# Attention across the batch rows: value sums by TensorE with block-diagonal shares, in place of spread shares, VectorE products and GpSimd adds

### What is the reference?

```python
def _L3_attn_ref(src, in_proj_weight, in_proj_bias, out_proj_weight, out_proj_bias):
    h, d = (16, 64)
    s, b, f = src.shape                                  # 4, 512, 128
    qkv = jnp.einsum('sbf,pf->sbp', src, in_proj_weight) + in_proj_bias
    q, k, v = jnp.split(qkv, 3, axis=-1)                 # each 4 x 512 x 1024
    # to heads: (b * h) x s x d
    attn = jax.nn.softmax(jnp.einsum('nsd,ntd->nst', q / np.sqrt(d), k), axis=-1)
    out = jnp.einsum('nst,ntd->nsd', attn, v)            # 4 rows by 4 rows, for each token and head
    out = out @ out_proj_weight.T + out_proj_bias        # after the heads are merged again
...
x = _layernorm(x + _L3_attn_ref(x, ...), axis=-1)
x = _layernorm(x + _L3_xattn_ref(x, ctx_1024, ctx_1024, ...), axis=-1)
x = _layernorm(x + _L3_ffn_ref(x, ...), axis=-1)
```

### What does the change do?

Tokens of `xT` are stored tile by tile, so that 4 rows x 32 tokens lie side by side. V is made token-major: the tokens are the stationary operand and 512 features of `in_w` move. A pass goes over all 16 heads of a tile (8 pairs), so there are 4 softmax passes with 128 x 512 elements in place of 8. The shares are turned once per tile (`turn_p`), and for each pair VectorE multiplies them with a 32 x 32 identity (`expand`) into block-diagonal weights of 128 keys by 128 queries for each head and group of 32 tokens. TensorE multiplies v with these weights (`value`, 8 matmuls a pair, whose 64 columns of v are the stationary operand), and ScalarE moves the sum out with the bias of v (`lift`). `spread`, `weigh` and `add` are gone. The order of tasks is new, and the memset of `q_stack` on GpSimd writes 4-byte elements and waits for other semaphores.

```diff
+        xT_flat = xT[:].rearrange("p u n -> p (u n)")
+        xT_tiles = xT_flat.rearrange("p (c u n) -> p c u n", c=QT, u=B)
+        xT_groups = xT_flat.rearrange("p (r u m) -> p r u m", u=B, m=32)
...
+        same_token = k_parts[:].rearrange("p a n -> p (a n)").bitcast(F32)[:, 0:32]
...
+                        if grouped:
+                            nc.scalar.copy(xT_groups[:, :, u, :], psE[:, u % 2, :].rearrange("p (r m) -> p r m", m=32))\
+                                .then_inc(x_free, 1)
+                        else:
+                            nc.scalar.copy(xT[:, u, :], psE[:, u % 2, :]).then_inc(x_free, 1)
...
+        def x_tile_unit(u):
+            return xT_tiles[:, :, u, :]
...
+            def pair(n):
+                return divmod(n, 8)
+
+            last = 8 * QT
+            for b in range(-13, last + 6):
+                f = b + 10
+                if b % 8 == 7 and 0 <= b + 1 < last:
+                    put("turn_p", (b + 1) // 8)
+                if 0 <= b < last:
+                    put("expand", *pair(b))
+                if b % 8 == 6 and 0 <= b + 2 < last:
+                    put("shift", (b + 2) // 8)
+                    put("exp", (b + 2) // 8)
+                if 0 <= f + 1 < last:
+                    put("product", *pair(f + 1))
+                if 0 <= b - 1 < last:
+                    put("value", *pair(b - 1))
+                    put("lift", *pair(b - 1))
+                if 0 <= f + 3 < last:
+                    put("q", *pair(f + 3))
+                    put("k", *pair(f + 3))
+                if 0 <= b + 4 < last:
+                    put("v", *pair(b + 4))
+                if 0 <= b - 3 < last:
+                    put("out", *pair(b - 3))
+                if 0 <= f < last:
+                    put("score", *pair(f))
+                if b % 8 == 6 and 0 <= b + 2 < last:
+                    put("share", (b + 2) // 8)
+                if b >= 10 and b % 8 in (2, 3, 4, 5):
+                    put(("outT", "turn", "norm", "back")[b % 8 - 2], b // 8 - 1)
             return order
...
+            p3 = flat_q[:, 4096:5120].rearrange("p (r n) -> p r n", r=2)
             k3 = ring[:, 0:4096].rearrange("p (j s n) -> p j s n", j=8, s=B)
-            v3 = probs[:].rearrange("p a h s -> p (a h s)").rearrange("p (j t n) -> p j t n", j=8, t=B)
+            v3 = probs[:].rearrange("p a h s -> p (a h s)").rearrange("p (g f) -> p g f", g=4)
             products = [work[:].rearrange("p a (t n) -> p a t n", t=B), hid[:].rearrange("p a (t n) -> p a t n", t=B)]
-            weighed = [yt[:].rearrange("p s t n -> p s t n"), hres[:].rearrange("p s t n -> p s t n")]
-            summed = [o_raw[:].rearrange("p (s n) -> p s n", s=B), ot[:].rearrange("p s n -> p s n"),
-                      oT[:].rearrange("p (s n) -> p s n", s=B)]
+            own_keys = [half_of[:].rearrange("p s t d -> p (s t d)")[:, a:a + 1024] for half_of in (yt, hres) for a in (0, 1024)]
...
 
                     pe.wait_ge(loads3, 16 * 4)
                     for item in order:
-                        task, i = item[0:2]
-                        if task in ("q", "k", "v"):
-                            j = 4 * (i % 2) + item[2]
+                        task, c = item[0:2]
+                        if task in ("q", "k"):
                             out, full = bank_e(*item)
-                            at = "qkv".index(task) * LP + j * P
-                            c = i // 2
-                            nc.tensor.matmul(out, in_w[:, at:at + P], xT[:, :, c * P:(c + 1) * P], start=True,
+                            at = "qk".index(task) * LP + item[2] * P
+                            nc.tensor.matmul(out, in_w[:, at:at + P], xT_flat[:, c * S:(c + 1) * S], start=True,
                                              stop=True).then_inc(full, 1)
+                        elif task == "v":
+                            part, g = divmod(item[2], G3)
+                            out, full = bank_e(*item)
+                            at = 2 * LP + part * 512
+                            nc.tensor.matmul(out, xT_flat[:, (c * G3 + g) * P:(c * G3 + g + 1) * P], in_w[:, at:at + 512],
+                                             start=True, stop=True).then_inc(full, 1)
                         elif task == "score":
-                            n, j = 4 * i + item[2], item[2]
+                            n, j = 8 * c + item[2], item[2]
                             if j == 0:
-                                since(pe, shifted, i)
+                                since(pe, shifted, c)
                             pe.wait_ge(multiplied, n + 1)
                             for s in range(B):
                                 last = nc.tensor.matmul(psA[32 * s:32 * s + 32, :], sum_heads[:, 32 * j:32 * j + 32],
-                                                        products[n % 2][:, s, :, :], start=j == 0, stop=j == 3,
-                                                        tile_position=(0, 32 * s))
+                                                        products[n % 2][:, s],
+                                                        start=j == 0, stop=j == 7, tile_position=(0, 32 * s))
                             last.then_inc(scored, 1)
-                        elif task == "spread":
-                            n, j = 4 * i + item[2], item[2]
-                            pe.wait_ge(shared, i + 1)
-                            since(pe, weighted, n)
-                            for s in range(B):
-                                last = nc.tensor.matmul(psM[:, s, :], spread_heads[32 * s:32 * s + 32, j * P:(j + 1) * P],
-                                                        p3[32 * s:32 * s + 32, i % 2, :, :], start=True, stop=True,
-                                                        tile_position=(32 * s, 0))
-                            last.then_inc(spread, 1)
+                        elif task == "turn_p":
+                            pe.wait_ge(shared, c + 1)
+                            since(pe, expanded, 8 * (c - 1))
+                            turn(pe, psM[:, c % 2, :], p3[:, c % 2, :].rearrange("p (g n) -> p g n", g=G3))\
+                                .then_inc(turned_p, 1)
+                        elif task == "value":
+                            n, j = 8 * c + item[2], item[2]
+                            pe.wait_ge(expanded, n + 1)
+                            wait_freed(pe, "v", c, G3 * (j // 4) + G3 - 1)
+                            since(pe, lifted, n - 1)
+                            weights = own_keys[n % 4].rearrange("p (h g n) -> p h g n", h=2, g=G3)
+                            for g in range(G3):
+                                for h in range(2):
+                                    at = (2 * j + h) * LD
+                                    last = nc.tensor.matmul(psM[LD * h:LD * h + LD, 2 + n % 2, g * P:(g + 1) * P],
+                                                            v3[:, g, at:at + LD], weights[:, h, g, :], start=True,
+                                                            stop=True, tile_position=(0, LD * h))
+                            last.then_inc(valued, 1)
                         elif task == "out":
-                            n, j = 4 * i + item[2], 4 * (i % 2) + item[2]
-                            pe.wait_ge(added, n + 1)
+                            n, j = 8 * c + item[2], item[2]
+                            pe.wait_ge(lifted, n + 1)
                             if j == 0:
-                                since(pe, out_taken, i // 2)
+                                since(pe, out_taken, c)
                             nc.tensor.matmul(psB[:, :], out_w[:, j, :], summed[n % 3], start=j == 0, stop=j == 7)\
                                 .then_inc(projected, 1)
                         elif task == "turn":
-                            pe.wait_ge(out_taken, i + 1)
+                            pe.wait_ge(out_taken, c + 1)
                             out, full = bank_e(*item)
                             turn(pe, out, outT3.rearrange("p (s n) -> p s n", s=B)).then_inc(full, 1)
                         elif task == "back":
-                            pe.wait_ge(normed, i + 1)
+                            pe.wait_ge(normed, c + 1)
                             out, full = bank_e(*item)
-                            turn(pe, out, xt[:, :, i, :]).then_inc(full, 1)
+                            turn(pe, out, xt[:, :, c, :]).then_inc(full, 1)
 
                 @block.scalar
                 def _(act):
                     for item in order:
-                        task, i = item[0:2]
-                        if task in ("q", "k", "v"):
-                            n, j = 4 * (i - 2) + item[2], 4 * (i % 2) + item[2]
+                        task, c = item[0:2]
+                        if task in ("q", "k"):
+                            j = item[2]
                             src, free = wait_full(act, *item)
-                            if i >= 2:
```

(140 more changed lines are left out.)

11 lines of the change are left out of this document (4 added, 7 removed).

### Where does the old version spend its time?

The page is one execution under the profiler, slowest core; times in us unless marked ns, Lnnn a source line. Parts: engine busy times, 40 slices in busy tenths (PEclk is TensorE's granted clock), DMA queues, the critical chain, the costliest instruction groups (busy, mean ns, idle before and its releaser), DMA issues. The chain is left out here.

```text
span 2618.1 us, 43597 instructions
## 1 busy us (share of the span) xinstructions
PE 2092.9 (80%) x15027; PEld 1041.6 (40%) x15046; DVE 1541.3 (59%) x3259; ACT 1146.3 (44%) x2217; POOL 760.6 (29%) x943
## 2 busy tenths in 40 slices
PE   5799999987899998759999898856778776894373
PEld 1133455443333344635544443436722222342252
DVE  5678666567978733456665554343567775437124
ACT  1377766542377753214655667512332221260131
POOL 4111121124401110432121121134317666114653
PEclk8699999898799998777998999867978886985565
DMA  4400111100201000621110101026700000200354
GB/s 144 178 26 26 37 32 38 28 16 6 56 26 31 15 25 4 208 82 38 38 33 20 27 13 34 14 79 227 271 0 1 1 1 5 53 3 30 107 159 135
DMA packets 135671, 148.45 MB, mean 57 GB/s; under 512 B 29905, under 2 KB 120465, under 8 KB 134174
## 3 DMA queue, kind: packets, MB, share of 16 engines
q1 hardware_dynamic: 97374, 100.77, 12.9%
q10 hardware_dynamic: 30272, 28.79, 3.4%
q0 software_dynamic: 7808, 16.10, 1.8%
HBM read 72.61 MB, written 26.99 MB: 38 GB/s over the span
## 5 line engine op out<-in xcount | busy, mean ns | idle before, releaser
L1546 DVE TENSOR_REDUCE maxima<-psM 128x2 f32<-128x1024 f32 (+4 forms) x640 | 678.4, 1082 | 348.4 <-PE psM L1217 135.6
L1410 ACT ACTIVATE probs<-psE 128x512 f32<-128x512 f32 (+2 forms) x1248 | 698.9, 584 | 398.8 <-PE psE L1240 186.4
L1240 PE MATMUL psE<-q_stack,k_stack 53*128 53x512 bf16 (+3 forms) x1152 | 372.3, 360 | 43.8 <-ACT probs L1410 33.8
L1217 PE MATMUL psM<-k_stack,q_stack 51*128 51x512 bf16 (+3 forms) x1280 | 352.1, 350 | 9.4 <-DVE maxima L1546 6.0
L1694 POOL TENSOR_SCALAR pool_t<-mean_var 128x4 f32<-128x4 f32 x60 | 15.0, 249 | 655.6 <-DVE mean_var L1471 651.9
L1240 PEld LDWEIGHTS psE<-q_stack,k_stack 53*128 53x128 bf16 x1152 | 98.0, 94 | 244.2 <-ACT probs L1410 158.1
L2245 POOL DMA_INDIRECT by_token<-probs,y_slot x148 | 141.7, 957 | 145.6 <-DVEq L2189 124.9
L1217 PEld LDWEIGHTS psM<-k_stack,q_stack 51*128 51x128 bf16 x1280 | 101.7, 97 | 164.6 <-issue 88.0
L2021 ACT COPY probs<-psE 128x128 f32<-128x128 f32 x148 | 39.2, 265 | 286.3 <-PE psE L1950 95.0
L1147 PE MATMUL psM<-masks_bf,ident_bf 64*128 64x128 bf16 (+2 forms) x832 | 154.6, 268 | 5.0 <-DMA k_stack<-k_parts 4.9
L1260 PE MATMUL psB<-probs,values 128*32 128x256 f32 (+3 forms) x1728 | 155.6, 432 | 1.4 <-ACT probs L1410 0.9
(11 more groups left out here) (475 smaller groups left out, 3844.0 us busy)
## 6 DMA issues: line engine op xcount, KB each, us to landing
q_stack<-q_parts SPq DMA_DIRECT2D x432, 64.0 KB
values<-experts_dram SPq DMA_DIRECT2D x40, 514.0 KB
values<-experts_dram SPq DMA_DIRECT2D x79, 128.5 KB, 2.1
k_stack<-k_parts SPq DMA_DIRECT2D x156, 64.0 KB
hid<-experts_dram SPq DMA_DIRECT2D x15, 514.0 KB
work<-experts_dram SPq DMA_DIRECT2D x15, 514.0 KB
sorted<-hid ACTq DMA_DIRECT2D x7, 1024.0 KB, 10.7
c_values<-sorted ACTq DMA_DIRECT2D x78, 65.0 KB
```

Source lines behind the costliest of these rows:

```text
L1217: out, len(heads), keys, lo, max_mask(c, t), lambda i, to, start, stop: nc.tensor.matmul(to, q_stack[lo:lo + R_MAX, job.a % Q_SLOTS, pair_ ...
L1240: lambda h, to, start, stop: nc.tensor.matmul(to, ks[lo:lo + R_END, pairs[h], k * P:k * P + c.kn], q_stack[lo:lo + R_END, job.a % Q_SLOTS, ...
L1410: nc.scalar.activation(probs[0:c.kn, m % 2, heads[0]:heads[-1] + 1, q0:S], psE[0:c.kn, n % 2, 0:len(heads) * (S - q0)].rearrange("p (h q) ...
L1546: nc.vector.tensor_reduce(top, psM[:, at:at + len(banks), 0:per * keys].rearrange("p b (h k) -> p b h k", h=per), AX_X, ALU.max, negate=Tr ...
```

### How long did it take before?

| what | value |
|---|---|
| time, median of 3 runs | 2604.16 us |
| lowest and highest run | 2599.05 and 2606.44 us |
| span of the profiled execution | 2618.1 us |
| TensorE busy | 2092.9 us (80%) |
| VectorE busy | 1541.3 us (59%) |
| ScalarE busy | 1146.3 us (44%) |
| GpSimd busy | 760.6 us (29%) |
| first q matmul of the stage to its last copy into `xT` | 1911.0 to 2213.2 us |

### Faster or slower?

The kernel now needs 3.2% less time.

| | before | after |
|---|---|---|
| time, median | 2601.61 us | 2513.59 us |
| lowest and highest | 2598.94 and 2606.44 us | 2505.09 and 2522.71 us |
| ratio, 95% interval | | 0.968 [0.9633, 0.9727] |
| span of the profiled execution | 2618.1 us | 2520.9 us |
| first q matmul of the stage to its last copy into `xT` | 302.2 us | 218.2 us |

The kernel is 88 us faster by the medians, and the stage alone is 84 us shorter (302.2 - 218.2). The stage is therefore what is compared from here on.

What follows compares the result with a forecast made beforehand. TensorE was expected to become the limit at 6.6 us a pair: 211 us for 32 pairs, about 247 us with first products, softmax gaps and tail. That made 53 us less, 2550 us, range 2505 to 2590.

Steps and rivals of the forecast that it cites:

- the loop that the change was to break: Attention stage before: VectorE's weighted product and TensorE's spread wait on each other over one PSUM bank set, over 7 us a pair.
- The loop between spread and weighed product sets the step, over 7 us a pair.: Stage before: this mutual wait, not either engine alone, was said to set each pair's step at over 7 us.
- TensorE becomes the limit, VectorE needs about 4.5 us a step.: Stage after: VectorE, with a 1.15 us expansion replacing the 2.29 us product, needs about 4.5 us; TensorE 6.0 to 7.0.
- The value sums take up to 2.4 us a pair, a step 6.6 us.: TensorE after: 16 value records bounded at 2.4 us from a turn's four at 0.60; whole step say 6.6 us.
- Less if the two column halves overlap: Caveat on TensorE's value sums: below the 2.4 us bound if the column halves overlap; no separate size given.
- The GpSimd memset leaves the end, and GpSimd no longer slows VectorE.: Kernel end and stage: the memset no longer sits at the end and GpSimd stops slowing VectorE; no separate size given.
- TensorE at its lower clock ends slower.: Stage after: short matmuls and waits keep the clock near half, step nears 10.5 us, kernel 2650 us; slower overall 0.07.

### Why the prediction came out as it did

The forecast was 2550 us, 53 us less; measured were 2513.59 us, 88 us less than before. The direction held, and the time lay in the range, near its lower end; the gain was 1.7 times the one forecast, since the stage came out at 218 us and not at about 247. That the direction held is in part luck, as the loop that the change was to break was not what made most of the kernel before's steps long.

**The main cause.** TensorE had nearly the same work in both kernels: 1.14 us a pair for the spread of the shares, 1.09 us for the value sums in their place, and four projections and the scores around them. What the change took away is TensorE's waiting. In the kernel before its idle time in the stage was 74.7 us of 302.2, and its granted clock 0.82 (in the 9.5 us that follow on one wait of 2.56 us and hold another of 2.48 it was 0.50, the level of 1.2 GHz); after, it is 17.2 us of 218.2 at 0.96. The largest part is order: where a unit of four pairs ended, the first spread of the next stood last in TensorE's order, VectorE waited 6.2 us for it, and then TensorE for VectorE. With that one task moved a step ahead in the kernel before, and nothing else changed, the stage fell from 302.2 to 261.4 us, 41 of the 84 us. Behind it stood VectorE's load: with the weighed product also cut to half of the tokens, the stage fell to 243.5 us, 18 more. The other way round, the kernel after with its expansions done three times (223 us of VectorE work, where the kernel before had 210) took 250.0 us in the stage.

**"The loop between spread and weighed product sets the step, over 7 us a pair."** The two wait for each other, as they share one set of PSUM banks, and this loop was taken for the limit. This step failed. On the timeline of the kernel before, the steps of one unit of four pairs took 6.8, 8.7, 5.8 and 10.7 us. The third is TensorE's own work, with the loop in place; the others are long by the late spread, the softmax on VectorE and the lower clock behind them. The mean of a steady part was read as if each step had it. With only the first spread of a unit moved, and the loop left as it was, the stage fell to 261.4 us. The 56.6 us that VectorE waited ahead of the weighed product were those of one of two buffers, which take the first and third pairs of a unit. The other 16 of the 32 products waited 10.4 us in all:

```profile
L2452 DVE TENSOR_TENSOR hres<-psM,probs 128x2048 f32<-128x2048 f32 x16 | 36.6, 2286 | 10.4 <-PE psM L2370 5.8 <-issue 3.8 <-DVE xt L947 0.7
```

**"TensorE becomes the limit, VectorE needs about 4.5 us a step."** Right. VectorE was busy 146.7 us for 32 pairs, 4.6 us each, and doing every expansion twice (39 us more) lengthened the stage by 9.8 us only. The expansion was put at 1.15 us and took 1.22.

**"The value sums take up to 2.4 us a pair, a step 6.6 us."** This is the mis-sized term, and the largest part of the miss. They took 1.09 us, and a step without turns 5.8; by the forecast's sum, 0.8 us over 32 pairs are 26 of the 29 us that the stage was forecast too long. (On the trace the split is another: from the first to the last value sums pass 157.1 us, and ahead of and behind them 61.1, as projections and scores run ahead of the pairs.) The bound came from a turn, whose four records of 128 columns, each across the whole width, took 0.60 us with their latency. The two heads of a pair use different halves of the columns and run side by side: put into the same half, the same 16 records took 1.96 us and the stage 238.0 us. So even one after another they stay under the 2.4 us, in which the latency was counted four times. "Less if the two column halves overlap" was named in the forecast, but its step of 6.6 us still left 2.0 us for them. The Trainium skill, "TensorE: Matmul & The Clock Gate", section "Part 3: Packing small matmuls", says that matmuls at different tile positions of the array run concurrently; this trace agrees, with 1.09 against 1.96 us.

**"The GpSimd memset leaves the end, and GpSimd no longer slows VectorE."** Right, and small. In the kernel before, the timeline of the end shows the memset and a 128 x 4 operation of the last norm that ends with it:

```profile
2197.26 10.34 POOL L2479 MEMSET q_stack<- 128x12288 bf16 x1
...
2203.42 4.20 DVE L943 TENSOR_SCALAR var_eps<-mean_var 128x4 f32<-128x4 f32 x1
```

After, the memset runs 40 us ahead of the end in 5.2 us and the operation takes 0.17 us: 4 us gained. Half of the q-by-k products had taken 2636 ns beside GpSimd's adds and take 2290 ns now. With the adds cut to a quarter of the tokens in the kernel before, which took GpSimd's busy time from 175.7 to 83.7 us, its stage was 12 us shorter; what the rest of the adds cost was not measured.

**"TensorE at its lower clock ends slower."** Did not come: with 17.2 us without work in place of 74.7 the granted clock rose to 0.96. The 2650 us named for this case do not follow from the forecast's own sum either: 32 steps of 10.5 us, and 36 us around them, are a stage of 372 us and a kernel of about 2676.

**Open.** Between the kernel before with its spread moved and its weighed product halved (243.5 us) and the kernel after (218.2 us) lie 25 us that no run isolated. By the traces, 37.1 us against 47.9 pass up to the first weighed product or value sums, 183.5 against 157.1 from there to the last, and 22.9 against 13.2 behind it. The memset at the end is 4 of them; GpSimd's adds, which kept it busy for 158.7 of the 183.5 us and are gone after, 4 softmax passes in place of 8, a shorter way from the last shares to the projection, and scores made ten pairs ahead in place of eight are candidates.

### What carries over to other kernels?

Before a mean step time is put down to a loop, look at the single steps on the timeline: where they differ by their place in a block, the order of the tasks may be at fault, and a single moved task can be worth half of a rewrite. When work moves to TensorE, price small matmuls by where they lie in the array, as halves of the columns can share the time. An engine whose load is far from the limit in sum (210 of 302 us) can still cost time once the other waits are gone, so repeat the reading after each repair.

### What did the runs show of the hardware that was not expected?

Two matmul streams with all 128 rows and 64 columns each ran side by side: 16 records took 1.09 us in different column halves and 1.96 us in the same one, and their weight loads (137 ns each by the median, 16 of them) did not show beside either.

A GpSimd memset took its time by elements and not by bytes: 12,288 of 2 bytes took 10.34 us, 6,144 of 4 bytes 5.22 us, for the same bytes a partition.

GpSimd and VectorE hold each other up for whole instructions. In the kernel before, an add of GpSimd with no q-by-k product ahead of it took 2.34 us; begun just behind a q-by-k product of 2.28 us it took 4.33 us. A product begun during an add took 3.21 us there, and 3.85 us in the kernel with the spread moved. The weighed product, with one operand in PSUM, stayed at 2.29 us. The Trainium skill, "SBUF — State Buffer", section "Who interferes with whom", says that a VectorE instruction with two SBUF inputs contends with a GpSimd instruction that reads SBUF; this trace agrees, with these numbers.
